# Fewer mask products, other gathers and unread matmuls around two waits of TensorE, in a convolution, attention and experts kernel

### What is the reference?

```python
kc, vc = kb.mean(3), vb.mean(3)                      # 256 blocks of 4 tokens
sc = einsum(q, kc) * scale                           # scores against block means
pc = msoftmax(sc, blk_end <= t)                      # masked: only blocks that have ended
oc = einsum(pc, vc)
top_idx = top_k(where(not_own, pc, -1), 1)           # the best other block
sk, sv = take(kb, [own, top_idx]), take(vb, [own, top_idx])
of = msoftmax(q . sk, pos <= t) . sv                 # own block and best block
ow = softmax(q . k[t-1:t+1]) . v[t-1:t+1]            # window of two tokens
o  = g0 * oc + g1 * of + g2 * ow                     # gates: sigmoid of a projection
x  = x + o @ Wo
```

### What was edited?

The masks of a unit are added after its second pair of heads, in two products that each cover two heads, instead of one product for each head. In the halves g = 0 four units are gathered whole instead of two, and VectorE's low part is made two units later there. Ahead of the wait for the attention outputs TensorE makes 6 (g = 0) or 10 (g = 1) products of identity and mask into the bank that the next product overwrites, and 6 ahead of the first layer; nobody reads them. VectorE takes the moments of the later norms first, and the first segment's own-block scores move to its third unit, as in the other segments.

```diff
+        WARM = (6, 10)
+        WHOLE_UNITS = (2 * CH, CH)
         def gathered_whole(u):
-            return u % PER < CH
+            return u % PER < WHOLE_UNITS[unit(u)[1]]
...
                         elif name == "ot":
+                            if n == 0:
+                                keep_warm(bank, WARM[g])
                             pe.wait_ge(o_ready, R * (seg + 1))
...
+                    def keep_warm(bank, count):
+                        for n in range(count):
+                            nc.tensor.matmul(bank, identb[:], maskb[:], start=True, stop=True)
...
                             rows = slice(h * DH, (h + 1) * DH)
-                            nc.tensor.matmul(score(u, h), qT[rows, a, t * P:(t + 1) * P], k_mean[rows, seg // G % 2, a, 0:n],
-                                             start=True, stop=False)
-                        for h in range(2 * pair, 2 * pair + 2):
-                            last = nc.tensor.matmul(score(u, h)[:, g * P:n], identb[:], maskb[:, 0:P], start=False, stop=True)
-                        last.then_inc(first_pair if pair == 0 else s_ready, 1)
+                            last = nc.tensor.matmul(score(u, h), qT[rows, a, t * P:(t + 1) * P], k_mean[rows, seg // G % 2, a, 0:n],
+                                                    start=pair == 0, stop=False)
+                        if pair == 0:
+                            last.then_inc(first_pair, 1)
+                        else:
+                            for b in range(2):
+                                masked = ps[:, b, :].rearrange("p (k x) -> p k x", k=PAIRS)[:, :, g * P:n]
+                                last = nc.tensor.matmul(masked, identb[:], maskb[:, 0:PAIRS * P].rearrange("p (k x) -> p k x", k=PAIRS),
+                                                        start=False, stop=True)
+                            last.then_inc(s_ready, 1)
...
+                    keep_warm(ps[:, XBANK + XBANKS - 1, :], WARM[0])
                     pe.wait_ge(layer_weights_in, 16 * LATE_LOADS)
...
+                    for k in range(G, GROUPS):
+                        moments(dve, xa, slots_of(k), slots_of(k), R * NORMS.index(("head", k)))
                     block_mean(0)
                     largest(0)
-                    own_scores(0, range(3))
-                    window_max(0, 0)
-                    for k in range(G, GROUPS):
-                        moments(dve, xa, slots_of(k), slots_of(k), R * NORMS.index(("head", k)))
...
-                            if q in (2, 3):
-                                low_part(dve, nc.vector, seg, q - 2, low_ready)
-                            if q == 2 and seg:
+                            if WHOLE_UNITS[seg % G] <= q < WHOLE_UNITS[seg % G] + CH:
+                                low_part(dve, nc.vector, seg, q - WHOLE_UNITS[seg % G], low_ready)
+                            if q == 2:
                                 own_scores(seg, range(3))
                                 window_max(seg, 0)
```

### What does the profiler show before the change?

One profiled execution on the slowest core, in us unless ns is written; L12 is line 12 of the kernel. 1 busy time (PEld: TensorE's weight loads), 2 busy tenths in 40 slices (PEclk: granted clock), 3 DMA queues, 4 the chain that ended last, 5 costly groups with the idle time before them and its releaser, 6 DMA issues.

```text
span 1211.8 us, 22954 instructions; the slowest of 8 cores (1203.8 to 1211.8 us)
## 1 busy us (share of the span) xinstructions
PE 1045.8 (86%) x7652; PEld 739.8 (61%) x7652; DVE 916.8 (76%) x1801; ACT 761.1 (63%) x2365; POOL 651.9 (54%) x1072
## 2 busy tenths in 40 slices
PE   2866589989998999889988998899899988996798
PEld 1634456656676667666765666667566766664566
DVE  2462288888888888878887887888888777788586
ACT  2331477776777677667766767677777665763233
POOL 1211155666657575766758575665757567465210
PEclk9877699998998999899998999899999897997899
DMA  4000000000000000000000000000000000002000
GB/s 120 18 1 18 9 1 10 2 9 2 9 1 10 6 23 2 9 2 9 2 9 2 28 2 9 2 9 1 10 7 4 1 10 1 10 1 71 1 19 18
DMA packets 8034, 14.53 MB, mean 12 GB/s; under 512 B 1208, under 2 KB 3968, under 8 KB 7792
## 3 DMA queue, kind: packets, MB, share of 16 engines
q1 hardware_dynamic: 7920, 13.08, 3.4%
HBM read 6.80 MB, written 2.10 MB: 7 GB/s over the span
## 4 chain that ended last, share of the span: by engine, by line
PE 42%; DVE 29%; ACT 11%; issue 5%; POOL 2%; DMA 1%; DVEq 0%; ACTq 0%; POOLq 0%
PE ps L1317 7%; PE ps L1283 5%; DVE neg_max L1724 5%; DVE o_tok L1796 5%; ACT e_tok L1103 5%; DVE hot L1733 4%; PE ps L1346 4%; PE ps L1248 3%; DVE lg L1747 3%; DVE prod L1741 3%; PE ps L1286 2%; PE ps L1220 2%; PE ps L1361 2%; PE ps L1439 2%; PE ps L1243 2%
## 5 line engine op out<-in xcount | busy, mean ns | idle before, releaser
L1103 ACT ACTIVATE e_tok<-ps,neg_max 128x128 f32<-128x128 f32 (+1 forms) x384 | 157.1, 423 | 136.8 <-DVE neg_max L1724 135.9
L1317 PE MATMUL ps<-kv_part,hot 128*128 128x256 f32 x1280 | 212.2, 309 | 5.3 <-DVE prod L1741 5.3
L1317 PEld LDWEIGHTS ps<-kv_part,hot 128*128 128x128 f32 x1280 | 175.8, 194 | 25.9 <-issue 17.9
L1733 DVE TENSOR_SCALAR hot<-ps,e_top 128x512 bf16<-128x512 f32 x192 | 137.2, 737 | 40.2 <-ACT e_blk L1040 34.5
L1283 PE MATMUL ps<-k_mean,big_a 32*128 32x256 f32 (+1 forms) x1024 | 157.8, 385 | 6.0 <-ACT e_tok L1103 5.4
L971 POOL TENSOR_TENSOR terms<-v_sel,pt 128x512 f32<-128x512 f32 x126 | 143.2, 1201 | 4.9
L1741 DVE TENSOR_TENSOR prod<-ps,qs 128x512 f32<-128x512 f32 x128 | 87.8, 686 | 76.2 <-ACT v_sel L1160 75.8
L1796 DVE TENSOR_REDUCE o_tok<-terms 128x256 f32<-128x1792 f32 (+1 forms) x64 | 141.5, 2211 | 0.5 <-POOL terms L1502 0.4
L1040 ACT ACTIVATE e_blk<-ps 128x512 f32<-128x512 f32 x192 | 116.3, 631 | 28.9 <-PE ps L1346 27.1
L1346 PE MATMUL ps<-const,e_tok 128*128 128x128 f32 x768 | 121.0, 281 | 1.8 <-ACT pv_t L1040 1.2
L1283 PEld LDWEIGHTS ps<-k_mean,big_a 32*128 32x128 f32 x1024 | 79.9, 190 | 57.5 <-issue 44.8
(11 more groups left out here) (239 smaller groups left out, 2330.0 us busy)
## 6 DMA issues: line engine op xcount, KB each, us to landing
kv_prev<-kv SPq DMA_DIRECT2D x16, 254.0 KB
w<-nsa_w SPq DMA_DIRECT2D x1, 1050.0 KB
w<-nsa_w SPq DMA_DIRECT2D x2, 525.0 KB, 3.7
kv<-x SPq DMA_DIRECT2D x2, 512.0 KB, 6.9
x_store<-v_sel SPq DMA_DIRECT2D x2, 512.0 KB, 2.7
own_prod<-moe_w SPq DMA_DIRECT2D x2, 512.0 KB, 4.9
qs<-x_store SPq DMA_DIRECT2D x2, 512.0 KB, 4.7
out<-kv SPq DMA_DIRECT2D x4, 256.0 KB, 2.1
```

What stands on the lines that cost most here:

```text
L1103: nc.scalar.activation(e_tok[:, s % 2, h, 0:n], score(s, h), ACT.Exp, bias=max_of(s)[:, h:h + 1], accum_out=sums[:, t, 0, a * HC + h:a * H ...
L1317: last = nc.tensor.matmul(dst, one, kv_part[:, c, part, a * HC + h, :], start=(c == 0 and part == 0), stop=(c == g and part == PARTS - 1))
L1733: nc.vector.tensor_scalar(hot0[:, c, :], x_bank(("e", u, c)), e_top[:, 0:1], None, ALU.is_ge).then_inc(hot0_ready, 1)
```

### How long did it take before?

| | before |
|---|---|
| time, median of 3 runs | 1216.5 us (1216.21 to 1217.02) |
| profiled execution: time, and span of its slowest core | 1213.64 us, 1211.8 us |
| spans of the 8 cores | 1203.8 to 1211.8 us |
| busy: TensorE (PE), VectorE (DVE), ScalarE (ACT), GpSimd (POOL) | 1045.8, 916.8, 761.1, 651.9 us |
| chain that ended last, by engine | PE 42%, DVE 29%, ACT 11%, issue 5% |
| granted TensorE clock: 0 to 110, 110 to 140, 140 to 215, 215 to 1120, 1120 to 1211.8 us | 0.87, 0.61, 0.91, 0.95, 0.94 |

### What was expected?

In the layers the bound was taken to change from unit to unit, the chain of waits running through TensorE, VectorE and ScalarE. Sum: 1216.5 - 9 - 6 - 5 + 4 - 2 = 1198.5 us; predicted 1198, between 1184 and 1209.

### What happened to the run time?

Faster: a run takes 1.3% less time than it did.

The changed kernel took 1204.67 us in the median of 7 runs, the kernel before 1217.02 us beside it. The ratio is 0.9865, with a 95% interval of 0.9839 to 0.989: about 16 us less. The time lies in the predicted range, 1184 to 1209 us around 1198.

What follows compares the result with a forecast made beforehand.

Steps and rivals of the forecast that it cites:

- The start: First layer's start: TensorE's 10.27 us idle for VectorE's first candidates goes, less about 1.6 us of moved scores; 9 us off.
- The unread products at the outputs: At TensorE's waits for attention outputs: nearly free products keep the granted clock from falling; 6 us off over sixteen places.
- The strongest way to slower: Outputs come before unread products end; all 134 (31 us) and 14 us of gathering land on the path: about 1252 us; slower 0.04.
- Merged masks: TensorE's mask products, half as many and twice as wide, spare some 20 us of busy time, 5 us on the path.
- Whole gathering: 16 more whole units add 14 us of TensorE, perhaps 4 on the path; VectorE's split leaving crowded units takes 2 off.

### Why was the prediction right, and what its terms missed?

**Main cause.** The kernel got faster, from 1217.02 to 1204.67 us (ratio 0.9865), because of two things. VectorE no longer stands for a DMA ahead of the first unit: with its old order put back alone, the stretch from the first projection to the first attention outputs rose from 93.0 to 104.5 us. And TensorE's granted clock is at its full level when the attention outputs arrive: without the unread products ahead of them, the rest of the layers rose from 892.4 to 911.2 us and the kernel took 1219.25 us, ratio 1.0051. Against these two stands the gathering of four units whole in the halves g = 0, with VectorE's low part for the split gathers moved behind them, which cost 7.7 us of these two stretches: with two units whole the kernel took 1188.99 us, ratio 0.9786.

One path through the kernels adds up. With VectorE's new order, the merged masks and the six products ahead of the first layer, but no products at the outputs and two whole units, the start is 90.4 us against 103.8 before (-13.4) and the layers 902.6 against 900.9 (+1.7). The products at the outputs take 15.2 us off the layers (887.4) and leave the start (90.3). Four whole units add 2.7 and 5.0 us (93.0 and 892.4). With +3.1 us before the first projection and -1.1 us at the end that makes -17.3 us on the median core. The +1.7 us hides the merged masks, which alone were worth 2.8 us in the layers, so some 4.5 us there are not accounted for.

**The start (forecast -9 us): right.** The forecast took TensorE's 10.27 us of idle time before the first candidates for the price of VectorE's fixed order, less 1.6 us of moved scores. The wait went to 0.41 us, and the old order alone costs 11.5 us; there GpSimd's product with the previous keys waited 10.36 us for the DMA. The forecast left out that the first projection would come later, by 3.1 us, of which the six unread products ahead of the layer make 2.1. They are repaid on most cores: without them the first two projections ran at 1.2 GHz again (2.07 against 1.12 us), and from the end of the barrier to the first outputs it took 99.9 us in place of 97.0. A fall of the clock in the first units is left as it was: four transposes take 1.11 us there (1.06 before) instead of 0.66.

**The unread products at the outputs (forecast -6 us): right in kind, forecast at a third of their size.** The forecast priced them by the eight transposes right behind the wait, 1.94 us at half clock against 1.45 us in the mean. That mean held slow ones itself, and the fall lasts longer than the transposes. Without the products the clock was 0.50 in the whole stretch from 505 to 510 us on one core, with TensorE busy all of it, and the 16 products of the output projection took 3.78 us against 2.05. Summed over the layers on that core, TensorE was at 1.2 GHz for 82 us without them and 30 us with them. Half clock does half of the work, so these 52 us are worth at most 26 us, by estimate; measured were 15.2 to 18.8 us of time, by how many units are gathered whole. The term was to be summed over all the work done at the lower clock after a wait.

The products do not always keep the clock up; they also take its return on themselves. With two units whole, ten of them took 3.07 us instead of 2.32 at one place while the clock came back, and the transposes behind ran at full clock.

The products themselves cost nothing, as forecast: without them TensorE waited 33.9 us for the outputs on core 4, with them 5.3 us, and the 128 at the outputs fill the difference. The strongest way to slower, that all of them would lie on the path, did not come about: the outputs are still the last to arrive, by 0.27 to 0.43 us in 15 of 16 places.

The Trainium skill, page "TensorE: Matmul & The Clock Gate", section "HAM oscillation — how this bites in real kernels", describes a kernel that falls back to the lower clock at each of its waits and pays the change every time. The traces agree: without the products the lower clock came back on core 4 at six of the seven places where a second half's outputs come in a first half, and the output projection there took 2.94 to 3.78 us against 2.05.

**Merged masks (forecast -5 us): near in size, and only beside the unread products.** 74.8 us of mask products became 51.1 us, and going back to one for each head cost 4.0 us in the two stretches, though the time shows no difference (ratio 0.989 against 0.9865, intervals overlapping). Without the unread products at the outputs, and with two units whole, the layers took 902.6 us with merged masks and 900.9 us in the kernel before: no gain shows there.

**Whole gathering (forecast +4 us on TensorE, -2 us for VectorE's low part moved away): wrong in size.** TensorE's 13.3 us more were foreseen (14 us), but 7.7 us of time came of them and not 2. The step that failed is the share on the path: it was guessed, and the low part was counted where it leaves and not where it goes. The longer gathers and the leaving of the low part fall into the step from a first half's outputs to those of its second half, and this step became shorter, by 12.6 us in sum on core 0. The next step, into which the low part moves, became longer by 17.0 us.

The total fell near the forecast partly by luck. The products brought 9 us more than forecast and VectorE's order 2.5 us more; the gathers cost 6 us more, the layers lacked some 4.5 us by a cause not found, and the first projection came 3 us later. These went opposite ways.

**Left open.** After the change the unchanged convolution let the layers begin at between 112.2 and 120.2 us on the eight cores, before at 110.4 to 112.2 us, which makes the slowest core several us longer than the median one. The spread is there without the six unread products too (111.3 to 118.0 us), and in other executions of the kernel before the spans of the cores lie as far apart (1203.0 to 1217.8 us in one), so it is not shown to come from the change. Nor do the runs tell why the merged masks win nothing without the products, or whether the moved low part alone makes the loss of the next step.

### What carries over to other kernels?

A short wait of the matrix engine can cost nearly as much again when the granted clock falls around it and dense work follows: here waits of 2.4 to 2.7 us cost some 2 us more each, 15.2 to 18.8 us over eight pairs of halves. So look at the clock in the windows around and after the wait, not at the wait alone. Products nobody reads, put into a bank that is overwritten next and sized to end just before the data arrive, cost nothing here and kept the clock up, or brought it back in time. A fixed order of an engine should not put a wait for a DMA ahead of work that is ready. And each part of a bundle deserves its own run, for here one of them cost 7.7 us under cover of the others.

### What did the runs show of the hardware?

- Without the unread products, on core 4, the granted clock went from 1.00 to 0.50 at the end of a wait of 2.68 us, after 10 us in which TensorE was busy for 9.0. It then stayed down although TensorE was busy for all of the next 5 us, and came back only in the window after (0.79). Around the waits of 1.7 us for the outputs of first halves it stayed at 1.00.
- In the kernel before, on core 4, it went from 1.00 to 0.50 at 385 us with no wait over 0.77 us in the 8 us ahead; TensorE was busy 4.26 and 4.05 us of the two stretches of 5 us ahead of it.
- In the windows of 5 us at these places the clock showed 1.00, 0.50 and, in the windows where it changed, mixtures of the two.
- The whole fp32 gather of a unit (four heads, 256 columns each, eight instructions) took 1.97 us at full clock on core 4 (at 250 us) and 3.55 us on core 5 (at 139 us), nearly all of it at half clock.
